# Decoder layer in seven stages on one core: loads of two stages moved ahead, and products without a reader on TensorE at three stage ends and in one opening

### Which function is being tuned?

```python
# x: (8, 512, 256), ctx: (8, 1601, 128), float32
x = x + latent_attn(layernorm(x))          # 16 heads of 64, keys and values from a latent of 64, causal
n = layernorm(x)
# 16 heads of 16; self attention (causal) plus attention over the 1601 rows of ctx
y = softmax(mask(q @ k.T / 4)) @ v + softmax(qc @ kc.T / 4) @ vc
x = x + y @ Wp + bp
# mixture of experts, 8 (the last is a no-op), top 2, 512 tokens each
x = x + moe(layernorm(x))
```

### What was edited?

In the latent stage the sync engine loads the keys and queries of the attention's first step, once the stores of the tiles that they read have landed, into the still unused `d_kc` and `d_future`. At the end of the attention it loads context and tokens of the cross stage's first batch. The clearing of the paddings of `q2` and `k2` goes from VectorE to GpSimd. In the first batch of the cross stage the product with the output weights goes from job 0 to job 8, and the parts of the normalization from jobs 0, 1, 8, 13 to 8, 9, 10, 13. TensorE gets 28, 20 and 16 products that nobody reads at the end of three stages, and one behind each of the 65 jobs of the mixed stage's opening.

```diff
@@ latent_stage, sync
             slotted_steps(sp, B, K, batch)
+            wait_apart(sp, passed, lat_out, B * 48)
+            load_latent(sp, g, g["b_k1"], g["b_k2"], g["b_v"], 0, g["b_keys_in"])
+            wait_apart(sp, passed, q_out[0], B * 32)
+            load_queries(sp, g, g["b_q1"], g["b_q2"], 0, g["b_q_in"])
+            sp.wait_ge(q_out[1], B * 32)
             sp.wait_ge(g["in_rest"], 16 * 24)
-            sp.wait_ge(lat_out, B * 48)
-            for half in range(2):
-                sp.wait_ge(q_out[half], B * 32)
@@ latent_stage, tensor
             slotted_steps(pe, B, K, batch)
+            pe.wait_ge(low, (B - 1) * JOBS + 1)
+            for _ in range(28):
+                nc.tensor.matmul(pL[:, :], g["wth"][:, 0, 0:P], g["wth"][:, 1, 0:S], start=True, stop=True)
@@ latent_attention, sync
-            load_keys(0)
-            for n in range(3):
+            for n in range(1, 3):
                 load_q(n)
+            sp.wait_ge(ones_set, 2)
             sp.wait_ge(job_read, len(MAXIMA) + 1)
             row(0)
...
             steps(body)
+            load_context(sp, g, i, 0)
+            load_tokens(sp, g, i, 0)
 
         @block.gpsimd
         def _(pool):
+            pool.wait_ge(ones_set, 1)
+            for k in range(K):
+                nc.gpsimd.memset(q2[k][LD:R, :, :].bitcast(F32), 0.0)
+            for k in range(KB):
+                last = nc.gpsimd.memset(k2[k][LD:R + 1, :].bitcast(F32), 1.0)
+            last.then_inc(ones_set, 1)
@@ latent_attention, vector
-            for k in range(K):
-                nc.vector.memset(q2[k][LD:R, :, :].bitcast(F32), 0.0)
-            for k in range(KB):
-                last = nc.vector.memset(k2[k][LD:R + 1, :].bitcast(F32), 1.0)
-            last.then_inc(ones_set, 1)
             nc.vector.memset(future[:, 0:S - P], 0.0)
             nc.vector.tensor_copy(future[:, S - P:S], g["mask_n"][:, :]).then_inc(ones_set, 1)
-            dve.wait_ge(ones_set, 2)
+            dve.wait_ge(ones_set, 1)
@@ latent_attention, tensor
             sums(STEPS - 1, K - 1)
+            pe.wait_ge(exp_done, STEPS * TT)
+            for _ in range(20):
+                nc.tensor.matmul(pS[:, 0, 0, :], k1[keys(STEPS - 1)][:, 0:P], k1[keys(STEPS - 1)][:, 0:S], start=True, stop=True)
@@ cross_stage
-        OUTPUT_AT, NORM_AT, TURN_AT = 0, (0, 1, 8, 13), 17
+        TURN_AT = 17
+        def places(b):
+            return (8, (8, 9, 10, 13)) if isinstance(b, int) else (0, (0, 1, 8, 13))
@@ cross_stage, sync
-            load_context(0)
             load_z(0)
-            load_x(0)
@@ cross_stage, tensor
             batches(pe, batch)
+            pe.wait_ge(xn_ready, B)
+            pe.wait_ge(ones_set, 2)
+            pe.wait_ge(g["d_in_cross"], 16 * 2 * 2 * 3)
+            for _ in range(16):
+                nc.tensor.matmul(pO[:, 0:2, :].rearrange("p t d -> p (t d)"), g["d_kc"][:, 0, 0:P], g["d_kc"][:, 1, 0:S], start=True, stop=True)
@@ mixed_attention, tensor
+            def keep_clock(count):
+                for _ in range(count):
+                    nc.tensor.matmul(pS[:, 0, 0, :], kc[0][:, 0, 0:P], kc[0][:, 1, 0:S], start=True, stop=True)
+
+            pe.wait_ge(in_cross[0], 16 * LOADS)
             for number in opening:
                 make(number)
+                keep_clock(1)
```

More of the change, by code:

```diff
@@ L494, in _, with load_queries, load_latent, load_context @@
             slotted_steps(pe, B, K, batch)
-def latent_attention(nc, g):
+            pe.wait_ge(low, (B - 1) * JOBS + 1)
+            for _ in range(28):
+                nc.tensor.matmul(pL[:, :], g["wth"][:, 0, 0:P], g["wth"][:, 1, 0:S], start=True, stop=True)
+def load_queries(sp, g, q1, q2, it, sem):
+    for src, dst in ((g["q0h"], q1[0:LD, :, :]), (g["q0l"], q1[LD:P, :, :]), (g["q0h"], q2[0:LD, :, :])):
+        sp.dma_start(dst.bitcast(F32), src[it].rearrange("(a d) n -> d a n", a=2)).then_inc(sem, 16)
+def load_latent(sp, g, k1, k2, v, b, sem):
+    sp.dma_start(k1[:, :].bitcast(F32), g["lat_h"][b]).then_inc(sem, 16)
+    sp.dma_start(k2[0:LD, :].bitcast(F32), g["lat_l"][b]).then_inc(sem, 16)
+    sp.dma_start(v[:, :, :], g["lat_v"][b]).then_inc(sem, 16)
+def load_context(sp, g, i, b):
+    c = g["c_ctx"]
+    sp.dma_start(c[:, 0:CT - 1, :], i["ctx"][b, 0:(CT - 1) * P].rearrange("(t p) d -> p t d", p=P)).then_inc(g["c_c_in"], 16)
+    sp.dma_start(c[0:LAST, CT - 1, :], i["ctx"][b, (CT - 1) * P:SC]).then_inc(g["c_c_in"], 16)
+def load_tokens(sp, g, i, b):
+    sp.dma_start(g["c_x"][:, :, :], i["x"][b].rearrange("(t p) d -> p t d", p=P)).then_inc(g["c_x_in"], 16)
+def latent_attention(nc, g, i):
     with ExitStack() as ctx:
@@ L504, in latent_attention @@
         K = 4
-        q1 = [r.sb(f"b_q1_{k}", [P, 2, S], F32R) for k in range(K)]
+        q1 = [g["b_q1"]] + [r.sb(f"b_q1_{k}", [P, 2, S], F32R) for k in range(1, K)]
         R = 96
-        q2 = [r.sb(f"b_q2_{k}", [R + 1, 2, S], F32R) for k in range(K)]
+        q2 = [g["b_q2"]] + [r.sb(f"b_q2_{k}", [R + 1, 2, S], F32R) for k in range(1, K)]
         KB = 2
-        k1 = [r.sb(f"b_k1_{k}", [P, S], F32R) for k in range(KB)]
-        k2 = [r.sb(f"b_k2_{k}", [R + 1, S], F32R) for k in range(KB)]
-        v = [r.sb(f"b_v_{k}", [P, TT, LD], F32) for k in range(KB)]
+        k1 = [g["b_k1"]] + [r.sb(f"b_k1_{k}", [P, S], F32R) for k in range(1, KB)]
+        k2 = [g["b_k2"]] + [r.sb(f"b_k2_{k}", [R + 1, S], F32R) for k in range(1, KB)]
+        v = [g["b_v"]] + [r.sb(f"b_v_{k}", [P, TT, LD], F32) for k in range(1, KB)]
         negm = [r.sb(f"b_negm_{k}", [P, 2 * TT], F32) for k in range(K)]
@@ L526, in latent_attention @@
         KZ = 2
-        q_in = [r.sem(f"b_q_in_{k}") for k in range(K)]
+        q_in = [g["b_q_in"]] + [r.sem(f"b_q_in_{k}") for k in range(1, K)]
         row_in = [r.sem(f"b_row_in_{k}") for k in range(2)]
         stored = [r.sem(f"b_stored_{k}") for k in range(KZ)]
-        keys_in = [r.sem(f"b_keys_in_{k}") for k in range(KB)]
+        keys_in = [g["b_keys_in"]] + [r.sem(f"b_keys_in_{k}") for k in range(1, KB)]
         ones_set, job_done, job_read = (r.sem(n) for n in ("b_ones_set", "b_job_done", "b_job_read"))
@@ L572, in load_q @@
                 k = it % K
-                for src, dst in ((g["q0h"], q1[k][0:LD]), (g["q0l"], q1[k][LD:P]), (g["q0h"], q2[k][0:LD])):
-                    sp.dma_start(dst.bitcast(F32), src[it].rearrange("(a d) n -> d a n", a=2)).then_inc(q_in[k], 16)
+                load_queries(sp, g, q1[k], q2[k], it, q_in[k])
             def load_keys(b):
                 k = b % KB
-                sp.dma_start(k1[k][:, :].bitcast(F32), g["lat_h"][b]).then_inc(keys_in[k], 16)
-                sp.dma_start(k2[k][0:LD, :].bitcast(F32), g["lat_l"][b]).then_inc(keys_in[k], 16)
-                sp.dma_start(v[k][:, :, :], g["lat_v"][b]).then_inc(keys_in[k], 16)
+                load_latent(sp, g, k1[k], k2[k], v[k], b, keys_in[k])
             def row(k):
                 sp.dma_start(q2[k][R:R + 1, :, :].bitcast(F32), mT[k][:, :].bitcast(F32)).then_inc(row_in[k % 2], 16)
-            load_keys(0)
-            for n in range(3):
+            for n in range(1, 3):
                 load_q(n)
+            sp.wait_ge(ones_set, 2)
             sp.wait_ge(job_read, len(MAXIMA) + 1)
@@ L753, in scores @@
                 if j == 0:
-                    pe.wait_ge(ones_set, 1)
+                    pe.wait_ge(ones_set, 2)
                     pe.wait_ge(row_in[k % 2], (it // 2) * 16 + 16)
@@ L848, in cross_stage @@
         z = r.sb("c_z", [P, PAIRS, S], F32)
-        x = r.sb("c_x", [P, TT, D], F32)
+        x, c = g["c_x"], g["c_ctx"]
         xn = r.sb("c_xn", [P, TT, D], F32)
         xnT = r.sb("c_xnT", [P, DC, S], F32)
-        c = r.sb("c_ctx", [P, CT, CW], F32)
         cT = r.sb("c_ctxT", [P, SC], F32)
@@ L864, in cross_stage @@
         pJ = r.ps("c_pJ", [P, 4, 512])
-        z_in, x_in, c_in, chain_s, ones_set, interleaved = (r.sem(n) for n in (
-            "c_z_in", "c_x_in", "c_c_in", "c_chain", "c_ones_set", "c_interleaved"))
+        z_in, chain_s, ones_set, interleaved = (r.sem(n) for n in ("c_z_in", "c_chain", "c_ones_set", "c_interleaved"))
+        x_in, c_in = g["c_x_in"], g["c_c_in"]
         o_done, xn_ready, tr_done, xnT_ready = (r.sem(n) for n in ("c_o_done", "c_xn_ready", "c_tr_done", "c_xnT_ready"))
@@ L902, in _ @@
         def _(sp):
-            def load_context(b):
-                sp.dma_start(c[:, 0:CT - 1, :], i["ctx"][b, 0:(CT - 1) * P].rearrange("(t p) d -> p t d", p=P)).then_inc(c_in, 16)
-                sp.dma_start(c[0:LAST, CT - 1, :], i["ctx"][b, (CT - 1) * P:SC]).then_inc(c_in, 16)
             def load_z(b):
                 sp.dma_start(z[:, :, :], g["z0"][bass.ds(b * PAIRS, PAIRS)].rearrange("q p n -> p q n")).then_inc(z_in, 16)
-            def load_x(b):
-                sp.dma_start(x[:, :, :], i["x"][b].rearrange("(t p) d -> p t d", p=P)).then_inc(x_in, 16)
             def batch(b, follow):
@@ L915, in batch @@
```

(25 more changed lines are left out.)

### Where does the old version spend its time?

The page is one execution under the profiler, slowest core; times in us unless marked ns, Lnnn a source line. Parts: engine busy times, 40 slices in busy tenths (PEclk is TensorE's granted clock), DMA queues, the critical chain, the costliest instruction groups (busy, mean ns, idle before and its releaser), DMA issues. The chain is left out here.

```text
span 2920.1 us, 45974 instructions
## 1 busy us (share of the span) xinstructions
PE 2654.8 (91%) x16002; PEld 1512.9 (52%) x16002; DVE 2087.4 (71%) x5551; ACT 1589.7 (54%) x2136; POOL 783.1 (27%) x996
## 2 busy tenths in 40 slices
PE   6879999999689897999999999999999999965598
PEld 5656666665466664444444444444444444354487
DVE  5758888887344537788888888888888888557454
ACT  3424344444122222778878878878878878820232
POOL 1027777778100001111111111111111111115322
PEclk9979999999899997899999999999999999976799
DMA  7865444443568686334424424423433423042253
GB/s 237 314 223 138 134 132 135 136 130 98 201 228 293 233 287 182 75 60 82 80 57 81 81 61 76 87 59 72 87 62 69 87 64 67 5 137 79 62 130 65
DMA packets 217860, 356.57 MB, mean 122 GB/s; under 512 B 53365, under 2 KB 103827, under 8 KB 217528
## 3 DMA queue, kind: packets, MB, share of 16 engines
q1 hardware_dynamic: 199800, 325.58, 41.9%
q0 software_dynamic: 8640, 11.58, 1.9%
q10 hardware_dynamic: 9216, 16.78, 1.5%
HBM read 209.10 MB, written 148.64 MB: 123 GB/s over the span
## 5 line engine op out<-in xcount | busy, mean ns | idle before, releaser
L1433 ACT ACTIVATE d_prob<-d_pS 128x1024 f32<-128x1024 f32 (+4 forms) x1088 | 1004.2, 958 | 275.5 <-PE d_pS L1512 271.2
L1362 DVE TENSOR_REDUCE d_part<-d_pM 128x1 f32<-128x512 f32 x1008 | 655.4, 686 | 64.7 <-PE d_pM L1483 48.5
L1530 PE MATMUL d_pY<-d_prob,d_v 128*17 128x512 f32 (+4 forms) x4352 | 545.0, 573 | 0.7 <-ACT d_prob L1433 0.6
L1483 PE MATMUL d_pM<-d_kc,d_qc 48*128 48x512 f32 x1272 | 514.8, 451 | 11.3 <-DVE d_mean L1390 6.2
L1512 PE MATMUL d_pS<-d_qc,d_kc 49*128 49x512 f32 (+1 forms) x1664 | 486.3, 448 | 14.2 <-ACT d_prob L1433 14.2
L1483 PEld LDWEIGHTS d_pM<-d_kc,d_qc 48*128 48x128 f32 x1272 | 224.2, 189 | 243.9 <-DVE d_part L1362 116.3
L708 ACT ACTIVATE b_prob<-b_pS 128x1024 f32<-128x1024 f32 (+3 forms) x256 | 179.9, 704 | 308.9 <-PE b_pS L761 306.9
L1298 POOL TENSOR_TENSOR d_kd<-d_kc 128x1024 fp32r<-128x1024 f32 x32 | 76.7, 2396 | 846.2 <-DMA d_kc<-c1h 461.2
L675 DVE RECIPROCAL b_rec<-b_pY 128x128 f32<-128x128 f32 x256 | 243.1, 953 | 75.8 <-PE b_pY L780 75.8
L1309 POOL TENSOR_SCALAR_AFFINE_SELECT d_prob<-d_prob 128x256 f32<-128x256 f32 x256 | 104.0, 406 | 707.7 <-ACT d_prob L1433 707.6
L1342 DVE CUSTOM_DVE_ANT_0 d_larger<-d_pM,d_future 128x384 f32<-128x384 f32 (+3 forms) x512 | 228.0, 488 | 78.8 <-PE d_pM L1471 40.7
(11 more groups left out here) (259 smaller groups left out, 4414.7 us busy)
## 6 DMA issues: line engine op xcount, KB each, us to landing
b_q<-q0h SPq DMA_DIRECT2D x128, 256.0 KB, 4.0
d_kc<-c1h SPq DMA_DIRECT2D x128, 200.2 KB, 6.8
d_v<-v SPq DMA_DIRECT2D x32, 544.0 KB
q0h<-a_qh SPq DMA_DIRECT2D x16, 1024.0 KB, 4.7
q0l<-a_ql SPq DMA_DIRECT2D x16, 1024.0 KB, 7.4
b_q<-q0l SPq DMA_DIRECT2D x64, 256.0 KB, 4.1
z<-b_z ACTq DMA_DIRECT2D x64, 256.0 KB, 2.0
c_z<-z SPq DMA_DIRECT2D x8, 2048.0 KB, 10.6
```

What stands on the lines that cost most here:

```text
L1362: nc.vector.tensor_reduce(part[k][:, c, n:n + 1], pM[:, slot, :], AX.X, ALU.max, negate=True).then_inc(job_read, 1)
L1433: nc.scalar.activation(prob[0:n, prob_slot(it, c), 2 * j:2 * j + 2, lo:S], pS[0:n, j, :, lo:S], ACT.Exp, scale=HW ** -0.5).then_inc(exp_do ...
L1483: nc.tensor.matmul(pM[:, slot, :], qc[k][half(a, PARTS), j, t * P:(t + 1) * P], kc[k][half(a, PARTS), j, n * S:(n + 1) * S], start=True, s ...
L1530: last = nc.tensor.matmul(pY[32 * h:32 * h + HW + 1, lo:S], v[k][0:n, c, :, h], prob[0:n, prob_slot(it, c), h, lo:S], start=j == 0, stop=c ...
```

### How fast was the old version?

| what | value |
|---|---|
| time, median of 3 runs | 2922.75 us (2917.15 to 2923.72) |
| profiled execution, its own time | 2921.84 us |
| span of its profile | 2920.1 us |
| TensorE busy | 2654.8 us (91%) |
| VectorE busy | 2087.4 us (71%) |
| ScalarE busy | 1589.7 us (54%) |
| GpSimd busy | 783.1 us (27%) |
| mean granted TensorE clock | 0.954 |

### Did it help?

New time over old: 1.0161, so slower.

| | before | with the change |
|---|---|---|
| median | 2920.95 us (2917.15 to 2923.72, 4 runs) | 2970.98 us (2963.96 to 2979.21, 4 runs) |
| profiled execution, its own time | 2921.84 us | 2965.37 us |
| span of its profile | 2920.1 us | 2963.5 us |
| TensorE busy | 2654.8 us | 2727.9 us |

The ratio is 1.0161, with a 95% interval of 1.0137 to 1.0185: 50 us slower, where 29 us faster was forecast. The profiled execution is one of two near 2965 us (2963.96 and 2965.37); the other two took 2976.59 and 2979.21 us, at a mean granted clock of 0.944 and 0.945 instead of 0.951.

What follows compares the result with a forecast made beforehand. Three stage borders bound the gain, TensorE running dense at the high clock between them: 6 + 2 + 8 + 3 + 12 = 31 us, less some 2 us, so 2922.75 - 29 = 2894 us, 8 times in 10 between 2880 and 2914.

Steps and rivals of the forecast that it cites:

- In the opening VectorE sets the pace, so 65 such products fit in TensorE's idle time if the clock stays high.: Mixed stage's opening: 65 filler products at about 0.23 us each fit in TensorE's idle time; the opening gains about 3 us.
- The clock would stay up through the opening and the loop: Mixed opening and the loop behind it: with filler the clock stays high; opening gains about 3 us, loop 12 us.
- The path to the slow side: Mixed opening: clock falls, 65 fillers at 0.46 us add up to 30 us, loop stays cold, 2938 us; chance slower 0.05.
- First border: Latent stage to attention: loading first keys and queries behind the stores saves 6 us, a warmer clock perhaps 2 us more.
- Second border: Attention to cross stage: four context jobs and four key jobs fit in front of the stage output, gaining about 8 us.
- Filler at the stages' ends: Attention's end: filler barely matters before the sparse output products; latent stage's end: first jobs on a warmer clock, perhaps 2 us.

### Why was the prediction wrong?

The main cause of the slowdown is the filler, the product that nobody reads, behind each of the 65 jobs of the mixed opening, and in it the number of rows. The jobs use 48 rows of the array, the filler 128, and at each change between the two TensorE didn't load the next weights under the product ahead. That cost 0.29 us per change at the low clock, two changes per job. The opening went from 36.7 to 92.0 us. With this filler alone added to the kernel before, the time rose from 2923.18 to 2979.43 us; with the whole change but without it, the time was 2912.67 us. With as many fillers of as many columns, but on 48 rows, the opening took 43.1 us; with 128 rows and a quarter of the columns 72.9 us; with the full filler in groups of five, so with a fifth of the changes, 54.4 us. These three tell the change of shape from the columns and from the number of fillers. By the second of them some 36 of the 55 us are the changes; the other 19 us are the columns of the 128-row fillers, which can't run beside a job as those on 48 rows do.

The Trainium skill, TensorEngine Tiling (Array Packing), Key Properties, states that a change of the tiling mode drains TensorE. The traces agree: 0.29 us without streaming at each change between 128 and 48 rows, and none between fillers and jobs of 48 rows, nor between 128 and 97 rows in the attention of the kernel before.

**"In the opening VectorE sets the pace, so 65 such products fit in TensorE's idle time if the clock stays high."** This step failed, and it decided the outcome. It priced a filler by its columns, from two products of the same shape standing one behind the other (0.23 us apart), and took the opening for paced by VectorE (busy 7.80 of 10 us), which with the filler waited for TensorE instead (busy 4.03). Two things were missed. The rows to be read were the shapes on either side: `128*128` for the filler, `48*128` for the jobs. And the room per job was small: 36.7 us for 65 jobs is 0.56 us each. Even at the high clock the pair didn't fit. In the changed kernel the first fillers ran at 1.00, and this is its timeline there:

```profile
1126.42 0.50 PE L1500 MATMUL d_pM<-d_ks,d_qs 48*128 48x256 f32 x2
1126.85 0.50 PE L1572 MATMUL d_pS<-d_kc 128*128 128x512 f32 x1
1127.28 0.50 PE L1500 MATMUL d_pM<-d_ks,d_qs 48*128 48x256 f32 x2
```

A job of 512 columns in all and its filler took 0.86 us, 0.43 us each of which 0.21 us is columns. An estimate from it: 65 x 0.86 = 56 us of opening at the high clock throughout, 19 us more than before. The condition in the prediction, "if the clock stays high", was not the one that mattered.

**The clock would stay up through the opening and the loop (15 us, the term called the weakest).** Wrong. The clock fell at about 1128 us, within 4 us of the opening's start, while the busy column showed TensorE full. That column counts the whole record of a product (0.79 us for 0.43 us of columns); about 6.5 of 10 us were streaming. Whether the gaps kept the clock down isn't shown: with fillers of 48 rows, which left hardly any gap, it stayed down too. And the price was too high: from the loop's first value product to its fourth it took 9.8 us at the low clock (change without any filler) and 6.2 us at the high one (fillers in groups of five), so that the 24 us at the low clock were worth about 9 us, by this estimate, and not 12.

**The path to the slow side.** The prediction named the right place and the right direction (65 fillers on a TensorE-bound opening), but with 30 us instead of 55 and as a way that needed the clock to fall first; it got a chance of 0.05. Its 30 us are 65 fillers at 0.46 us each; measured, the columns came to about 19 us, as part of them fell into TensorE's idle time. The changes of shape weren't in it at all: 0.29 us times 130 changes is 38 us at most, and the run with a quarter of the columns puts them at 36. So the place was right, but not the mechanism.

**First border, from the latent stage to the attention: 6 us from the load ahead, 2 us from the clock.** Measured: 1.2 us shorter from the last product with a reader to the first of the attention, and 0.2 us in the attention. The prediction took the 7.5 us between issue and first product for latency. The keys had landed 2.9 us after their issue; with the change they took 7.8 us, and the first queries 7.0 us (median), behind 2 MB of stores that were still under way. The DMA share was 1.03 from 170 to 180 and 1.04 from 180 to 190 us; before the change the engines had stood still there for about 2 us, and by this reading little more than that could be gained. The filler at this border added nothing: the wait was 15.4 us with it and without it.

**Second border, from the attention to the cross stage: 8 us.** Measured: 4.4 us with the filler there (from the last product of the attention to the second batch 67.7 us before, 63.3 us after), but 7.1 us without any filler (60.6 us). The output product started 0.5 us later than before, counted from the end of the attention, ran 2.6 us shorter, and what stood behind it took 2.3 us less. The work taken from behind the output was TensorE's, but VectorE had the normalization and the remaining key and value jobs to do there, and TensorE waited for it.

**Filler at the stages' ends (28, 20 and 16 products).** The sum gave it nothing but a part of the 2 us above. In the total it mattered as little as forecast: 2912.67 us with it, 2913.22 us without. But at the second border it wasn't neutral. There it cost some 3 us by the traces, as the clock came back later and the key jobs took 4.6 to 5.6 us instead of 2.93; a shorter stretch at the low clock in the mixed loop (19 against 31 us) made up for it, and that may be chance.

So what is left of the change without the opening's filler is 0.35% faster (ratio 0.9965, 0.9953 to 0.9978): about 5.8 us at the two borders by the trace of the changed kernel, and a rest that no run here pins down.

### What carries over to other kernels?

A product put in to fill TensorE's idle time should follow its neighbours' row count: read the `rows*columns` of both sides before its columns are priced, look in the trace whether products of these two counts already stand one behind the other without a gap (128 and 97 do here, 128 and 48 don't), and take the room from the time per job (here 0.56 us), not from the busy share. Filler that delays a fall of the clock can move the slow stretch onto work that counts, as at the second border. A load issued ahead of a full queue gains little more than what the DMA engines have idle in between (here about 2 us); look at the DMA share of the stretch first. When a busy column stands at 10.00 and the engine's clock is low, count the products in the stretch and multiply by the time of their columns before calling it dense.

### What did the runs show of the hardware?

- A change between products of 128 and of 48 rows cost 0.29 us at a granted clock of 0.50, whether the product ahead had 128 or 512 columns, and about 0.22 us at 1.00 (0.43 us for 0.21 us of columns).
- Products of 128 and of 97 rows alternate without such a gap (512 columns in 0.42 to 0.43 us at 0.50). Where between 97 and 48 rows the border lies, no run shows.
- Products of 48 rows in the two halves of the array overlap: 130 of them, most of 512 columns at 0.43 us, went through in 43.1 us.
- The clock, once down, came back in no opening in which filler and job alternated (openings of 43 to 94 us), with either shape, but did in the one with five fillers of 128 rows and 512 columns in a row, 31 us after its start. In the loop behind the openings at 0.50 it took between about 6 and 33 us. What decides it is open; no run was made for it.
